# One more group of lag in the convolution stage and in the normalising stage of a graph network kernel

**Profile.** One profiled execution on the slowest core, in us unless ns is written; L12 is line 12 of the kernel. 1 busy time (PEld: TensorE's weight loads), 2 busy tenths in 40 slices (PEclk: granted clock), 3 DMA queues, 4 the chain that ended last, 5 costly groups with the idle time before them and its releaser, 6 DMA issues. The chain is left out here.

```text
span 1700.4 us, 35243 instructions
## 1 busy us (share of the span) xinstructions
PE 1465.7 (86%) x7714; PEld 1033.2 (61%) x7714; DVE 1407.2 (83%) x4678; ACT 1179.8 (69%) x2908; POOL 993.3 (58%) x1014
## 2 busy tenths in 40 slices
PE   5400899999999958999999989999999999996664
PEld 2200677777777747887888865555555555545553
DVE  7827799999999957897989947888888888888997
ACT  6885355555555536776777757777777777777999
POOL 6000777766666537777777736666666666615442
PEclk9755999999999989999999989999999999999998
DMA  8899899999989947999988868788764544548997
GB/s 270 282 342 360 279 343 350 347 323 289 282 285 288 277 153 253 318 350 307 304 271 263 267 204 253 241 245 243 241 186 143 140 137 138 145 136 325 405 405 274
DMA packets 246910, 453.31 MB, mean 267 GB/s; under 512 B 39576, under 2 KB 41298, under 8 KB 246816
## 3 DMA queue, kind: packets, MB, share of 16 engines
q1 hardware_dynamic: 218128, 393.40, 66.9%
q0 software_dynamic: 28688, 58.89, 14.3%
HBM read 274.13 MB, written 178.01 MB: 266 GB/s over the span
## 5 line engine op out<-in xcount | busy, mean ns | idle before, releaser
L779 POOL DMA_INDIRECT gath<-MT,ROWI x294 | 318.0, 1082 | 197.5 <-PE bank L1616 113.3
L779 POOL DMA_INDIRECT gath<-XP,ROWI x294 | 293.5, 998 | 195.1 <-DMA XP<-page 70.6
L779 POOL DMA_INDIRECT gath<-G,ROWI x294 | 279.0, 949 | 117.6 <-issue 88.1
L875 ACT ACTIVATE page<-bank,b_sb 128x512 f32<-128x512 f32 x196 | 123.9, 683 | 153.2 <-PE bank L1513 153.2
L1521 PEld LDWEIGHTS bank<-w_sb,page 128*128 128x128 f32 x1568 | 190.4, 192 | 46.3 <-issue 46.3
L1521 PE MATMUL bank<-w_sb,page 128*128 128x128 f32 x1568 | 190.8, 275 | 0.0
L1547 PE MATMUL bank<-gath,onehot 128*128 128x128 f32 x1176 | 160.5, 288 | 35.1 <-DMA gath<-G,ROWI 34.3
L1513 PE MATMUL bank<-page,w_sb 128*128 128x512 f32 x392 | 184.8, 594 | 0.0
L1547 PEld LDWEIGHTS bank<-gath,onehot 128*128 128x128 f32 x1176 | 143.8, 198 | 38.8 <-issue 30.3
L901 ACT ACTIVATE page<-page,st_m,st_r 128x128 f32<-128x128 f32 x384 | 156.9, 479 | 0.0
L883 ACT ACTIVATE page<-bank,DINV 128x128 f32<-128x128 f32 x392 | 111.8, 368 | 58.6 <-PE bank L1521 58.6
(11 more groups left out here) (231 smaller groups left out, 3278.1 us busy)
## 6 DMA issues: line engine op xcount, KB each, us to landing
page<-YT SPq DMA_DIRECT2D x196, 256.0 KB, 4.3
MT<-page SPq DMA_DIRECT2D x98, 260.0 KB, 3.8
XP<-page SPq DMA_DIRECT2D x98, 256.0 KB, 3.0
page<-in_xT SPq DMA_DIRECT2D x98, 256.0 KB, 3.3
page<-DQ SPq DMA_DIRECT2D x98, 256.0 KB, 4.8
G<-page SPq DMA_DIRECT2D x98, 256.0 KB, 5.0
OWN<-page SPq DMA_DIRECT2D x98, 256.0 KB
page<-OWN SPq DMA_DIRECT2D x98, 256.0 KB
```

The costliest lines, as they stand in the source:

```text
L779: nc.gpsimd.indirect_dma_start(gath[k][:, w, 0:width], None, rows, bass.IndirectOffsetOnAxis(ap=ROWI[:, at:at + 1], axis=0)).then_inc(land ...
L875: last = nc.scalar.activation(rows[k], bank[2 + 2 * k + h][:], ACT.Relu, bias=b1_sb[:, h:h + 1])
```

**Timings so far.**

| | before |
|---|---|
| median of 3 runs | 1702.87 us |
| profiled execution | 1702.28 us, span 1700.4 us |
| TensorE busy | 1465.7 us (86%) |
| VectorE busy | 1407.2 us (83%) |
| ScalarE busy | 1179.8 us (69%) |
| GpSimd busy | 993.3 us (58%) |
| TensorE busy, 380 to 580 us (in `conv`) | 200.00 us, granted clock 1.00 |
| TensorE busy, 860 to 960 us (in `norm`) | 96.66 us, granted clock 1.00 |
| last gather of `conv` to first gather of `norm` | 28.24 us |
| aggregations of `norm`, first to last start | 621.3 to 989.1 us |

**Task.**

```python
def gcn_conv(x, W, b, src, dst, n):            # used twice, 128 -> 256 -> 128, relu between
    h = x @ W
    norm = dinv[src] * dinv[dst]
    agg = segment_sum(h[src] * norm[:, None], dst, num_segments=n)
    return agg + h * (dinv * dinv)[:, None] + b

x = _layernorm(x + out_of_two_convs)
# second layer, its attention columns:
att = sigmoid(xs @ W_att[:d] + xd @ W_att[d:] + b_att)      # xs = x[src], xd = x[dst]
messages = (xs @ W_msg + b_msg) * att
# segment_sum, a gated recurrent unit, batch norm, residual, layer norm
```

**Change tried.** In `conv` the W1 product moves from lag 2 to 3, the W2 product and the relu from 3 to 4, the scaling from 4 to 5, the own part on VectorE from 5 to 6, the stores from 6 to 7; the addition of b2 moves from 1 to 2, and the scaling on ScalarE gains a wait for the buffer's reader on VectorE. Aggregation, the one-hot matrices and the sum `a_T` keep their lags. In `norm` VectorE takes the attention columns at lag 8 for every group (before: at 7, and at 8 for the last seven), the MT store moves from 8 to 9, and the HN store stays at 8 and now stands ahead of it.

```diff
@@ SyncE, conv
-                if g := group_of(6):
+                if g := group_of(7):
                     k = g.slot(4)
                     wait(sp, a_gs, g.done())
                     sp.dma_start(group_of_table(G2, g), a_g[k]).then_inc(a_st[k], 16)
@@ SyncE, norm
-                if g := group_of(8):
+                if (g := group_of(8)) and not g.kept:
+                    wait(sp, n_hk, g.done())
+                    sp.dma_start(group_of_table(HN, g), n_h[g.slot(4)]).then_inc(h_st[g.slot(4)], 16)
+                if g := group_of(9):
                     k = g.slot(8)
                     wait(sp, n_mc, g.done())
                     sp.dma_start(group_of_table(MT, g), n_m[k][:]).then_inc(n_mst[k], 16)
-                    if not g.kept:
-                        wait(sp, n_hk, g.done())
-                        sp.dma_start(group_of_table(HN, g), n_h[g.slot(4)]).then_inc(h_st[g.slot(4)], 16)
-
-            run_pass(sp, norm, 8, unroll=8)
+
+            run_pass(sp, norm, 9, unroll=8)
@@ ScalarE, conv
-                if g := group_of(3):
+                if g := group_of(4):
                     k = g.slot(2)
                     wait(act, a_out, g.freed(2))
                     wait(act, a_hid, g.done())
...
-                if g := group_of(4):
+                if g := group_of(5):
                     k = g.slot(4)
                     wait(act, a_out, g.done())
                     wait(act, a_st[k], g.dma_freed(4))
+                    wait(act, a_rs, g.freed(4))
@@ VectorE, conv
-                if g := group_of(5):
+                if g := group_of(6):
                     k = g.slot(4)
                     wait(dve, a_xbs, g.done())
                     wait(dve, a_gs, g.done())
...
-                if g := group_of(1):
+                if g := group_of(2):
                     k = g.slot(4)
                     if not g.kept:
                         wait(dve, x_in[k], g.dma(4) + ROUND)
@@ VectorE, norm
-                g = group_of(7)
-                if g is None or g.fixed and g.index >= NG - 7:
-                    g = group_of(8)
-                    if g and g.fixed and g.index < NG - 7:
-                        g = None
-                if g:
+                if g := group_of(8):
                     both = bank[4 + g.slot(2)][:, 0:2 * J].rearrange("p (j a) -> p j a", j=J)
                     wait(dve, n_mm, g.done())
@@ TensorE, conv
-                if g := group_of(2):
+                if g := group_of(3):
                     k = g.slot(2)
                     wait(pe, a_trc, g.done())
                     wait(pe, a_relu, g.freed(2))
...
-                if g := group_of(3):
+                if g := group_of(4):
                     k = g.slot(2)
                     wait(pe, a_relu, g.done())
                     wait(pe, a_gs, g.freed(2))
```

More of the change, by code:

```diff
@@ L646, in conv_stored @@
                 wait_all_dmas(sp, own_st)
-            run_pass(sp, conv, 6)
+            run_pass(sp, conv, 7)
             general_clear(sp, 1, SUM, D, conv_stored)
@@ L885, in conv @@
                     last.then_inc(a_gs, 1)
-            run_pass(act, conv, 4)
+            run_pass(act, conv, 5)
             wait_all_dmas(act, a_st)
@@ L1240, in conv @@
                     nc.vector.tensor_tensor(by_tile(a_xb[k]), by_tile(kept(g) if g.kept else a_x[k]), row_b2, ALU.add).then_inc(a_xbs, 1)
-            both_ways(conv, 5)
+            both_ways(conv, 6)
             general_vector(dve, 1, D, link)
@@ L1528, in conv_begin @@
                 busy(5, 7, 3 * D)
-            both_ways(conv, 3, begin=conv_begin)
+            both_ways(conv, 4, begin=conv_begin)
             pe.wait_ge(a_gs, NG)
```

**Estimate beforehand.** TensorE was taken to bound the convolution and the gathers the normalising stage. The sum was 1702.9 us before, plus 2.5 for the convolution's start, minus 0.3 for the normalising half: 1705.1 us, predicted as 1705, range 1701.5 to 1708.

**Outcome.** The kernel needs nearly the same time, 0.22% more.

| | before | after |
|---|---|---|
| median | 1701.61 us (28 runs) | 1705.71 us (27 runs) |
| ratio to before | | 1.0022, 95% interval 1.0016 to 1.0028 |
| profiled execution's span | 1700.4 us | 1703.5 us |

The change makes the kernel slower by 0.22%, about 3.7 us (0.0022 of 1702 us; the interval spans 2.7 to 4.8 us). The program does the same work on TensorE (7714 products in both); what differs is when it does it and where it waits.

What follows compares the result with a forecast made beforehand.

Steps and rivals of the forecast that it cites:

- the 2.5 us: Start of the convolution: TensorE idles without products, fifth aggregation starts earlier, two products remain: 3.49 - 0.95 = 2.5 us later.
- rows land 3.74 us apart: Start of the convolution: GpSimd issues a gather every 1.25 us, so 3.74 us a group.
- the drain holds the same work in the same order: End of the convolution: unchanged drain work, so the 2.5 us delay from the start reaches the end of the stage.
- A longer drain: Convolution's end, rival in the follow-up runs: one more W1 and W2 product, 3.5 us, stand behind the last aggregation.
- the normalising stage gains nothing: Normalising stage: gathers are the bound, 367 us against 368, so this half gives 0, at most 1 us gained.
- VectorE's wait goes away: Normalising stage, 740 to 1000 us: the later copy removes VectorE's 25.3 us wait for the attention products.
- the last seven groups already used lag 8, so the drain stays: End of the normalising stage: the drain is unchanged by the later copy; no time of its own was given.
- 0.3 us gained: Normalising half's term in the sum, -0.3 us, from a forecast of 0, at most 1 us gained.
- No change: Whole kernel: the case of neither faster nor slower, chance 0.66, beside 0.12 for faster and 0.22 for slower.

Runs made afterwards that it cites:

- the half alone: The kernel before with only the `norm` edits (attention copy at lag 8, HN store first, MT store at lag 9): 1.0010 (0.9998 to 1.0022).
- the convolution's half alone: The kernel before with every edit of `conv` and none of `norm`: 1.0018 (1.0008 to 1.0028), about 3 us slower.

**Why the prediction was nearly right, and what it missed.**

**The main cause: products that TensorE used to do while it waited for the first gathers are now left for the end of a stage in which it has no spare time.** TensorE sets the pace of the convolution: busy for 200.00 of 200 us from 380 to 580 us, one group every 4.37 us, in both kernels. Only in the fill, the first groups, does it wait for rows. With both products one step later it does three aggregations before the first product, its fifth aggregation starts 0.93 us earlier, and a W1 and a W2 product (1.71 + 1.78 us) are still to do: 3.49 - 0.93 = 2.56 us. In two other traces of the same convolution code it starts 1.28 us earlier, which makes it 2.2 us. The prediction gave 2.5 us.

Eight kernels were profiled. Their times from TensorE's first aggregation to the end of its last W2 product fall into four cells (us; the parts of the change that don't touch this stage are ignored):

| | loads of x as early as before, or earlier | loads held back by the later addition of b2 |
|---|---|---|
| products at the old places in the fill | 433.66, 434.26, 433.02 | 435.37 |
| products at the new places in the fill | 435.82 | 438.34, 436.68, 436.97 |

In each column the later products cost about 2 us (2.2 and 2.0 between the means), whatever the drain was. The most direct run had the products at their old places for the first 48 steps alone, with the loads early and the changed drain: its last W2 product ended 2.45 us earlier than in the same kernel with the new places throughout, and its time was that of the kernel before, at 1.0001 (0.9987 to 1.0016). That is one trace against one, and two traces of the same code differ by up to 1.5 us; the size of 2 to 2.5 us is an estimate, its sign is shown.

**How the 2.5 us came out: the right balance, with the waits in other places.** The prediction took it that rows land 3.74 us apart and that TensorE would stand idle in front of the third and the fourth aggregation. It idled in front of the second (0.54 us), the third (2.70 us) and the fifth (0.25 us), and not in front of the fourth. That the fifth started within 0.1 us of the forecast is luck in part: in the two other traces it started 0.3 us earlier. The balance doesn't depend on it, since a stage without spare time pays at its end for what wasn't done at its start.

**"A longer drain" is the wrong name for it.** The prediction said that the drain holds the same work in the same order. Counted from the last aggregation it doesn't: after the change 13.33 us of TensorE's work stand behind it instead of 9.83, and it looks as if the drain had grown. With TensorE's drain of before and the fill of the change the kernel stayed 0.33% slower (0.21 to 0.45); with the products of the fill at their old places, the loads early and the drain of the change, no loss was measured (1.0001, 0.9987 to 1.0016). Where the engine is never idle between fill and drain, the 3.50 us that appear behind the last aggregation are the same that were left out in the fill.

**Right: the normalising stage gains nothing. Not right: that VectorE's wait goes away.** VectorE's wait for the attention products fell from 25.3 to 2.7 us (740 to 1000 us), but its wait in front of its next sum, for TensorE's aggregation or for no cause that the profile names, grew from 2.5 to 30.0 us. The wait moved. The gathers, issued every 1.25 us, kept their pace: 367.1 us before and after.

**Wrong: "the last seven groups already used lag 8, so the drain stays".** The copies did; the stores of MT went from lag 8 to 9 also there. Four of them now leave together at the end instead of three, and the next stage's first gather comes 4.54 to 4.70 us after the last copy in the four kernels with this edit, 3.83 to 4.03 us in the four without. That is 0.7 us lost where the prediction had 0.3 us gained; the time of the half alone, 1.0010 (0.9998 to 1.0022), is too coarse to show it. That the bunched stores are the cause is argued: they are what the edit changes at this end, and no run moves them alone.

**Missed: the later addition of b2 holds back the loads of the fill.** In the first four groups SyncE waits for this addition before it loads x, and the loads of xT and DQ stand behind. The Trainium skill's page "Perfetto Trace Analysis", section "DMA Instruction — HWDGE (DVE, Sync)", puts the wait for the semaphores of such a DMA on the sequencer that issues it, ahead of the start that the profile reports; the trace agrees: after the change x, xT and DQ leave at 180.15, 180.52 and 181.00 us, right behind the addition, which runs from 179.44 to 180.12 us. VectorE then waits for DQ, 16.0 us in ten waits against 1.7 us in one before:

```profile
198.96 0.69 DVE L1224 TENSOR_TENSOR page<-page 128x512 f32<-128x512 f32 x1 [5.02 <-DMA page<-DQ]
...
200.77 0.92 DVE L1217 TENSOR_SCALAR onehot<-iota_b,LOC,WD 128x172 f32<-128x172 f32 x3
...
202.25 1.11 PE L1501 MATMUL bank<-onehot,gath 128*128 128x172 f32 x6 [1.77 <-DMA gath<-XP,ROWI]
```

The one-hot matrix behind the 5.02 us wait is ready at 201.69 us and the aggregation that needs it starts at 202.25 us, after 1.77 us of waiting. The profile names the gather as the last to come; without that gather TensorE would still have waited 1.2 us. With the convolution's half alone the same aggregation started at 200.70 us, 0.10 us after its one-hot matrix was ready.

The cause of VectorE's waits is shown: with the loads early they fell from 17.0 to 2.1 us. What they cost in time is an estimate. The cells above give 1.5 to 1.7 us between the columns. Counted from the first gather of XP, the last W2 product ends 1.5 to 2.0 us later with held-back loads when the products are at their old places (442.52 against 440.54 and 441.05), where TensorE waited 2.6 us for VectorE's sums; with the products at the new places it ends at 443.73 to 445.19 us, against 443.75 with the loads early. There the early loads went with a first aggregation 0.9 us later and with a wait of 1.8 us for VectorE that has another source: VectorE's sum shares two buffers with the W1 product, and a later product frees them later.

**The sum.** Predicted were 2.5 - 0.3 = 2.2 us more and 1705 us; measured were 3.7 us (2.7 to 4.8) and 1705.71 us. The right mechanism was undersized by the 0.7 us of the MT stores, put at a gain of 0.3, and by what the held-back loads cost. That the absolute time came out within 0.7 us is luck: the prediction started from 1702.87 us, the median of three runs, and 28 runs gave 1701.61. "No change" was called the likeliest case, at 0.66, beside a sum of 2.2 us more. The measured slowdown of 0.22% is small, but its interval (0.16 to 0.28%) lies clear of none.

**What to carry to other kernels.**

Where one engine is busy from the fill of a stage to its last group, count what it does while it waits for its first inputs. A lag that moves work out of that time costs the work's duration less what the engine gains by reaching its next inputs earlier (here 3.49 us less 0.9 to 1.3), and nothing later in the stage gives it back. When a lag moves, look for every wait on the moved operation, also those of load and store queues that only matter in the first or last few groups: here one late wait in SyncE's program held up two other loads behind it. Count the buffers too: a reader that moves by a step takes that step from the writer of the same buffer. When a wait disappears on an engine which doesn't set the pace, look at its other waits before you book a gain: the time may have moved to the next one.

**What the runs showed of the hardware.**

TensorE stood idle for 74 us before `conv`. Its first three aggregations then took 2.00 to 2.05 us each after the change, the fourth 1.03 us and the fifth 1.11 us. The granted clock was 0.53 from 175 to 180 us and 0.50 from 180 to 185 us, which is the lower of the two levels (1.2 and 2.4 GHz), and 1.00 from 205 us. With the convolution's half alone, which is the same code in this stage, it was 1.00 from 175 to 180 us, and the first two aggregations took 1.11 us. That kernel's last W2 product ended 1.46 us earlier; how much of this is the clock stays open. It is one reason why single traces of a fill differ.

The first gather of G, which waits for the last stores of `conv`, came 4.56 to 6.29 us after the last W2 product in eight profiled kernels that end the stage in nearly the same way. Differences of 1 us between two traces at such a border are not evidence by themselves.
